# Moving vector-engine work and output products in a fused attention and feed-forward kernel

**Profiler page.** One profiled execution on the slowest core, in us unless ns is written; L12 is line 12 of the kernel. 1 busy time (PEld: TensorE's weight loads), 2 busy tenths in 40 slices (PEclk: granted clock), 3 DMA queues, 4 the chain that ended last, 5 costly groups with the idle time before them and its releaser, 6 DMA issues.

```text
span 1651.2 us, 46400 instructions; the slowest of 8 cores (1646.2 to 1651.2 us)
## 1 busy us (share of the span) xinstructions
PE 1570.1 (95%) x18007; PEld 616.6 (37%) x18007; DVE 888.6 (54%) x1453; ACT 1419.1 (86%) x1450; POOL 201.1 (12%) x280
## 2 busy tenths in 40 slices
PE   3869999999999999999999999888999999999999
PEld 2542243233234323323422432222334445445444
DVE  5864665654664675466566456422448453353353
ACT  5759999999999999999999999999995686676670
POOL 0231001100010000000000000004402102003200
PEclk9999999999999999999999999999999999999999
DMA  9724323333432433343243243256227528229923
GB/s 254 240 68 85 74 63 86 92 69 72 100 77 58 95 81 72 67 96 86 54 96 66 57 101 88 49 180 204 75 75 195 100 77 152 79 77 193 225 67 153
DMA packets 79316, 173.39 MB, mean 105 GB/s; under 512 B 9984, under 2 KB 33920, under 8 KB 78080
## 3 DMA queue, kind: packets, MB, share of 16 engines
q1 hardware_dynamic: 48960, 113.53, 21.4%
q0 software_dynamic: 30144, 56.90, 21.2%
HBM read 146.54 MB, written 33.03 MB: 109 GB/s over the span
## 4 chain that ended last, share of the span: by engine, by line
PE 81%; ACT 4%; DVE 3%; DVEq 2%; issue 2%; DMA 1%; ACTq 0%; SPq 0%
PE ps_m L1084 17%; PE ps_m L1067 17%; PE ps_x L295 17%; PE ps_m L896 10%; PE ps_m L926 10%; PE ps_m L1095 6%; ACT pp L1246 4%; PE ps_m L942 1%; PE ps_x L813 1%; DMA x2scr<-XT 1%; PE ps_x L290 1%; DVE wsum L1378 1%; DVEq L369 1%; DVEq L1347 1%; DVE prep L1372 0%
## 5 line engine op out<-in xcount | busy, mean ns | idle before, releaser
L1246 ACT ACTIVATE pp<-ps_m,biasM 128x1024 bf16<-128x1024 f32 x1024 | 1094.9, 1122 | 22.4 <-PE ps_m L1070 19.8
L1067 PE MATMUL ps_m<-qb,kb 64*128 64x512 bf16 x1024 | 394.9, 386 | 20.2 <-ACT pp L1246 14.0
L1084 PE MATMUL ps_m<-pp,vb 128*32 128x512 bf16 x4096 | 398.0, 389 | 0.6 <-DVE oraw L1278 0.5
L1070 PE MATMUL ps_m<-qb,kb 64*128 64x512 bf16 x1024 | 396.8, 388 | 0.0
L1067 PEld LDWEIGHTS ps_m<-qb,kb 64*128 64x128 bf16 x1024 | 94.5, 92 | 391.5 <-issue 391.2
L295 PE MATMUL ps_x<-XT,wqk 128*32 128x512 bf16 x2688 | 216.7, 383 | 5.7 <-DVE raw L330 5.7
L1095 PE MATMUL ps_m<-pp,mats 128*32 128x512 bf16 x2048 | 199.7, 380 | 0.0
L1084 PEld LDWEIGHTS ps_m<-pp,vb 128*32 128x32 bf16 x4096 | 99.9, 93 | 218.6 <-issue 218.5
L896 PE MATMUL ps_m<-prep,vb 128*128 128x512 bf16 x768 | 171.0, 379 | 0.0
L330 DVE TENSOR_SCALAR raw<-ps_x,cols 128x512 bf16<-128x512 f32 x89 | 66.7, 750 | 165.4 <-PE ps_x L295 164.5
L1576 POOL DMA_DIRECT2D prep<-qwT_in x96 | 50.8, 530 | 752.6 <-DVE prep L1348 752.6
(11 more groups left out here) (149 smaller groups left out, 1712.9 us busy)
## 6 DMA issues: line engine op xcount, KB each, us to landing
prep<-sT_in SPq DMA_DIRECT2D x96, 256.0 KB
XT<-rows_in POOLq DMA_DIRECT2D x48, 512.0 KB, 8.7
xt<-x_in SPq DMA_DIRECT2D x32, 512.0 KB, 7.8
prep<-qwT_in POOLq DMA_DIRECT2D x96, 128.0 KB, 4.3
w_bf<-wout SPq DMA_DIRECT2D x48, 256.0 KB, 4.4
swb<-raw SPq DMA_DIRECT2D x168, 64.0 KB, 2.3
XT<-x_in SPq DMA_DIRECT2D x16, 512.0 KB, 7.3
x2scr<-XT SPq DMA_DIRECT2D x16, 512.0 KB, 3.3
```

Of the source, the lines that this page charges most:

```text
L1067: t.matmul(ps_s[:, o0:o0 + 512], kb[0:64, k0:k0 + 128], qb_[0:64, q0:q0 + 512], start=True, stop=True, tile_position=(0, 0))
L1070: t.matmul(ps_s[:, o0 + 512:o0 + 1024], kb[64:128, k0:k0 + 128], qb_[64:128, q0:q0 + 512], start=True, stop=True, tile_position=(64, 0)).t ...
L1084: t.matmul(ps_o[32 * i:32 * i + 32, :], vb[:, v0 + 32 * i:v0 + 32 * i + 32], pp[:, h0:h0 + 512], start=(kt == 0), stop=(kt == 31), tile_po ...
L1246: s.activation(pp[:, (j % NPB) * 1024:(j % NPB) * 1024 + 1024], ps_s[:, (j % 2) * 1024:(j % 2) * 1024 + 1024], AF.Exp, bias=biasM[:, p % 2 ...
```

**Old kernel.**

| what | value |
|---|---|
| median of three runs | 1651.99 us |
| profiled execution, slowest core | 1652.82 us, span 1651.2 us |
| PE, ACT, DVE busy over the span | 95%, 86%, 54% |
| first step's exponential ends the first stage near | 122.2 us |
| granted TensorE clock, cores' mean | 0.992 to 0.996 |
| loads of 512 KB of x, issue to landing | 7.8 us |
| an output product behind attention (8 matmuls, one entry of the chain) | 1.85 us |
| DMA busy share, 0 to 20, 20 to 40, 40 to 60 us | 0.87, 0.99, 0.94 |

**Computes.**

```
q = rope((ln(x) @ Wq.T + bq)); k = rope((ln(x) @ Wk.T + bk)); v = ln(x) @ Wv.T + bv
attn = softmax(q @ k.T / sqrt(64));  x = x + (attn @ v) @ Wo.T + bo
w = (qweights / 7.5 - 1) * repeat(scale, 16)          # dequantised; the kernel adds lb @ la to it
h = ln(x)
for blk in range(3):
    y = gelu(ln(h @ w[2*blk].T + b + lora) * g + be)
    h = y @ w[2*blk+1].T + b + lora + h
out = x + h
```

**Patch.** Several pieces are changed at once. The 16 value evictions of the first stage are done by ScalarE, with a semaphore of their own. The rotation tables are loaded ahead of token group 26 and not ahead of group 14. The rotation of the third key group of pair 0 is done at the start of the second stage, and scores step 16 of pair 0 waits for it. In later pairs the last key group is rotated at step 53 and not 56. The centring of a prepared weight chunk (row mean subtracted), where its last use ends at a block's edge, is done at step 10 of the block and not at step 0. In the last pair nine output products are split: a part with the first seven of eight chunks (P), added to the residual, and a later use with the last chunk (F). The parts start at step 12, 20 products lie beside attention and 12 behind it. Two variance roots and the bias additions of GpSimd are placed at other steps. The part not shown passes the shifted semaphore counts on.

```
--- before.py
+++ after.py
@@ -31,23 +31,25 @@
 CUTS = (0, 2, 3, 5, 6, 8)
-OUT_CUTS = (0, 2, 4, 6, 8)
+PART = (0, 2, 3, 5, 6, 7)
+LAST = (7, 8)
 ONE = (0, 8)
...
     uses = [(0, "OB", 0, FIRST_CUTS), (5, "SEL", 0, ONE), (6, "OB", 1, CUTS)]
-    for q in range(1, 4):
-        s0 = 32 * q
-        if q > 1:
-            uses.append((s0, "O", 0, OUT_CUTS))
-        uses.append((s0 + 5, "SEL", 0, ONE))
-        if q > 1:
-            uses.append((s0 + 6, "O", 0, OUT_CUTS))
-            uses.append((s0 + 10, "O", 0, OUT_CUTS))
-        for n in (10, 14, 18, 22, 26)[q > 1:]:
-            uses.append((s0 + n, "O", 0, OUT_CUTS))
+    uses += [(12 + 5 * i, "P", i, PART) for i in range(4)]
+    uses += [(32, "P", 4, PART), (37, "SEL", 0, ONE), (38, "P", 5, PART), (43, "F", 0, LAST),
+             (44, "F", 1, LAST), (45, "P", 8, PART), (50, "F", 2, LAST), (51, "F", 3, LAST),
+             (52, "O", 6, CUTS), (57, "F", 4, LAST), (58, "F", 5, LAST), (59, "O", 7, CUTS)]
+    uses += [(64, "P", 9, PART), (69, "SEL", 0, ONE), (70, "P", 10, PART), (75, "F", 8, LAST),
+             (76, "F", 9, LAST), (77, "F", 10, LAST), (78, "O", 11, CUTS), (83, "O", 12, CUTS),
+             (88, "O", 13, CUTS)]
+    uses += [(96, "O", 14, CUTS), (101, "SEL", 0, ONE), (102, "O", 15, CUTS),
+             (107, "O", 16, CUTS), (112, "O", 17, CUTS), (117, "O", 18, CUTS),
+             (122, "O", 19, CUTS)]
     return uses
@@ -471,7 +474,7 @@
                             sy.dma_start(identf[:], identf_in).then_inc(c_id, 16)
-                        if g == 14:
+                        if g == 26:
                             sy.dma_start(ropC, ropeC).then_inc(c_rope, 16)
@@ -557,7 +566,10 @@
                             if u >= 4:
-                                t.wait_ge(aux_free, u - 3)
+                                if order[u - 4][1] == "V":
+                                    t.wait_ge(v1_free, freed(u - 4)[0])
+                                else:
+                                    t.wait_ge(aux_free, freed(u - 4)[1])
                             if kind == "N":
@@ -606,6 +625,12 @@
                                              AF.Identity).then_inc(x_t, 1)
+                        for u, (ko, kind, arg) in enumerate(order):
+                            if kind == "V" and ko + 2 == k:
+                                evict_v(s, arg, u)
+                    for u, (ko, kind, arg) in enumerate(order):
+                        if kind == "V" and ko + 2 >= 18:
+                            evict_v(s, arg, u)
                     bound_bias(s, 0)
@@ -641,8 +666,8 @@
                         if kind == "V":
-                            evict_proj(v, 0, kind, arg, u, ybank(u))
-                        elif kind == "N":
+                            return
+                        if kind == "N":
                             norm1_max(arg, u)
@@ -686,8 +711,6 @@
                             evict(kind, arg, u)
-                            if kind == "V" and arg == 13:
-                                rope("K", 2, 4)
                             if kind == "K" and arg == 7:
@@ -1057,6 +1080,8 @@
                             t.wait_ge(rope_done, 6 * (p + 1))
+                        if qk == 16 and p == 0:
+                            t.wait_ge(rope_done, 5)
                         if qk == 24 and p == 0:
...
@@ -1134,15 +1159,15 @@
                                      wo[:, f * 1024 + half * 512:f * 1024 + half * 512 + 512],
-                                     f == 0, f == 7)
-                        if f1 == 8:
+                                     first and f == f0, last and f == f1 - 1)
+                        if last:
                             ins.then_inc(aux_full, 1)
...
                         t.wait_ge(lab_ld[i % 2], 32 * (i // 2 + 1))
-                        t.wait_ge(aux_free, u - 1)
+                        t.wait_ge(aux_free, u - 1 - NV1)
                         strips(t, xbank(u), la[i % 2][:, c * 128:(c + 1) * 128],
@@ -1238,7 +1263,7 @@
                             s.wait_ge(bias_done, p + 1)
-                        if j in (896 + 64 + 20, 896 + 96 + 24):
+                        if j in (896 + 70, 896 + 112):
                             rstd2(s, 0 if j < 992 else 1)
@@ -1265,7 +1290,7 @@
                 ROPES = {(0, 18): ("K", 0, 0), (1, 2): ("K", 1, 1), (1, 12): ("K", 2, 2),
-                         (1, 24): ("K", 3, 3), (2, 10): ("Q", 0, 4), (2, 18): ("Q", 1, 5)}
+                         (1, 21): ("K", 3, 3), (2, 10): ("Q", 0, 4), (2, 18): ("Q", 1, 5)}
                 SQUARE = {0: 0, 1: 1, 2: 0, 3: 1, 4: 0, 5: 1}
@@ -1315,6 +1340,15 @@
                                         op1=ALU.mult).then_inc(hn_done, 1)
+                    def part_add(i, u):
+                        g, half = i // 2, i % 2
+                        c0 = g * 1024 + half * 512
+                        v.wait_ge(xb_done, g + 1)
+                        v.wait_ge(aux_full, u + 1)
+                        v.tensor_tensor(h[:, c0:c0 + 512], h[:, c0:c0 + 512], xbank(u),
+                                        ALU.add).then_inc(aux_free, 1)
@@ -1373,17 +1407,25 @@
                                 op1=ALU.add).then_inc(aux_free, 1)
-                            if half == 1:
-                                v.drain()
-                                v.reduce_sum(wsum[:, 0:1], Wf, axis=AX.X)
-                                v.drain()
-                                v.tensor_scalar(out=wsum[:, 1:2], in0=wsum[:, 0:1],
-                                                scalar1=-1.0 / D, scalar2=None, op0=ALU.mult)
-                                v.drain()
-                                v.tensor_scalar(out=wout[:, w0:w0 + 1024], in0=Wf,
-                                                scalar1=wsum[:, 1:2], scalar2=None,
-                                                op0=ALU.add).then_inc(w_done, 1)
+                    def w_center(unit):
+                        ci = unit // 2
+                        if ci // 8 % 2 == 1 or unit % 2 == 0:
+                            return
+                        w0 = (ci % 2) * 1024
+                        v.drain()
+                        v.reduce_sum(wsum[:, 0:1], Wf, axis=AX.X)
+                        v.drain()
+                        v.tensor_scalar(out=wsum[:, 1:2], in0=wsum[:, 0:1],
+                                        scalar1=-1.0 / D, scalar2=None, op0=ALU.mult)
+                        v.drain()
+                        v.tensor_scalar(out=wout[:, w0:w0 + 1024], in0=Wf,
+                                        scalar1=wsum[:, 1:2], scalar2=None,
+                                        op0=ALU.add).then_inc(w_done, 1)
+                    rope_a(v, 0, "K", 2, 4)
+                    rope_b(v, 0, "K", 2, 4, None)
                     rope_a(v, 0, "K", 3, 5)
@@ -1409,6 +1451,8 @@
                                     w_sum(arg, u)
+                                    if kt != 0:
+                                        w_center(arg)
                                 elif kind == "NK0":
@@ -1422,7 +1466,9 @@
                                     bias_out(arg, u)
-                                elif kind == "O":
+                                elif kind == "P":
+                                    part_add(arg, u)
+                                elif kind in ("F", "O"):
                                     out_add(arg, u)
@@ -1442,6 +1488,10 @@
                                 w_scale(row[3])
+                            if kt == 10 and j >= 32:
+                                edge = use_at(p, n - 11) if n > 10 else use_at(p - 1, 127)
+                                if edge is not None and edge[2] == "L":
+                                    w_center(edge[3])
                             if p < 7 and (n // 32, kt) in ROPES:
@@ -1552,6 +1602,10 @@
                                 blk_n += 1
+                            if kt == 10 and j >= 32:
+                                edge = use_at(p, n - 11) if n > 10 else use_at(p - 1, 127)
+                                if edge is not None and edge[2] == "L" and edge[3] % 2 == 1:
+                                    w_store(edge[3] // 2)
                             row = use_at(p, n)
@@ -1631,7 +1685,7 @@
                             c0 = g * 1024 + half * 512
-                            g_.wait_ge(exp_done, 896 + 20 + 5 * g + 2 * half)
+                            g_.wait_ge(exp_done, 896 + 14 + 5 * g + 2 * half)
                             ins = g_.tensor_tensor(h[:, c0:c0 + 512], h[:, c0:c0 + 512],
...
                         ins.then_inc(xb_done, 1)
```

More of the change, by code:

```diff
@@ L81, in make_plan @@
     n = sum(len(f) for f in first) + 8
-    plan, unit, out = [], 0, 0
+    plan, unit = [], 0
     for p in range(NPAIR):
@@ L90, in make_plan @@
                 unit += 1
-            if kind == "O":
-                arg = out
-                out += 1
             rows.append((s, len(cuts) - 1, kind, arg, n, cuts))
@@ L97, in make_plan @@
     assert unit == 96, unit
```

(37 more changed lines are left out.)

**Outcome.** Run time went up by 1.3%.

The changed kernel takes 1672.77 us in the median against 1651.99 us before; the ratio is 1.0126, 95% interval 1.0112 to 1.014. It is 1.3% slower, outside the range and on the side that was given 0.08.

A forecast was written before the change was run, and what follows sets the result against it. VectorE was taken to bound the first stage and TensorE attention, with idle TensorE time to fill in the last pair. Gains of 4 + 4 + 3 + 1.8, about 12 us, gave 1640 us, range 1632 to 1649.

The forecast's parts named there:

- the side that was given 0.08: Whole kernel: chance 0.08 of coming out slower, against 0.83 for faster by over 0.2% and 0.09 for within 0.2%.
- The rotation: Attention: moving the rotation to step 53 gains 4 of 8 us that TensorE waited for key eviction and squares.
- The tables: First stage: later table load may make VectorE wait some 5 us; the stage still gains 4 us net.
- the evictions: First stage: about six value evictions before the last statistics leave VectorE, 4 us gained.
- the last chain: First stage, chain leading to the bias: moved rotation and the evictions behind it shorten it by 3 to 4 us.
- The last pair: Last pair: split parts fill idle TensorE time at steps 12 to 31 and thin out the rest, 3 us gained.
- One product fewer behind attention: Behind attention: one output product fewer, 1.85 us in the table, gains about 1.8 us.
- Late centring: Attention, at the blocks' edges: the later centring adds little; no size given.
- The four terms: Gains summed: 4 us first stage, 4 attention, 3 last pair, 1.8 behind attention, given as about 12 us.
- The strongest way to a slower kernel: VectorE waits 10 us or more for tables, TensorE 5 us in last pair, other gains halved: near 1657 us.

**Why the prediction was wrong.**

The main cause of the measured outcome is the rotation of each pair's last key group, which moved from step 56 to step 53. With that alone put back the changed kernel takes 1652.81 us and not 1672.77; with that alone added to the kernel before, it takes 1671.98 us. The second cause is the later load of the rotation tables: with that alone put back the kernel takes 1660.65 us. With both put back it takes 1641.60 us, 9.1 us below the 1650.73 us that the kernel before took in the same series.

**The rotation, forecast as a gain of 4 us: wrong in sign.** I priced two waits of TensorE, 5.7 us for evictions of keys and 2.2 us for squares, as if both stood at this rotation, and took the move to relieve them. Their places in the trace before say otherwise: 5.2 of the 5.7 us stood at step 40 of a pair and the rest at step 26, and only the 2.2 us, at step 63, stood just behind the rotation. In pair 0, before, the wait of 1.50 us and the rotation are 23 us apart:

```profile
167.80 0.61 PE L295 MATMUL ps_x<-XT,wqk 128*32 128x512 bf16 x8 [1.50 <-DVE raw L330]
...
190.83 0.68 DVE L361 TENSOR_TENSOR swb<-swb,rop 128x1024 bf16<-128x1024 bf16 x1
```

I also looked at how much work stood beside the rotation and not at when its own input is there. The keys' halves are swapped by four copies that are issued in 2.43 us after the last key eviction and land later; in pair 0 the rotation could start at 192.11 us, 7.3 us after the start of that eviction. Step 53 is only four steps behind the eviction, about 4.3 us at the 17.1 us that 16 undisturbed steps take. So VectorE waited up to 5.1 us in each of seven pairs. VectorE is busy 53% of the span, and by that share alone it had room for such waits. But the eviction of a query projection stood behind the waiting rotation in its program: in pair 0 the projection's matmuls ended near 191.2 us and the eviction began at 194.87 us, behind the rotation. Steps 48 to 64 of the seven pairs took 140.8 us in sum and not 124.3, TensorE's waits for such evictions rose from 5.7 to 18.1 us, and with the rotation behind the eviction, at step 55, the sum was 123.8 us again. The loss differs from core to core, as these steps took 137.2 to 145.7 us, and the kernel's time is that of the slowest core. Putting the rotation back gives 20.0 us in time and 17.2 us in the cores' mean of these steps.

**The tables, forecast as a VectorE wait of some 5 us inside a net gain of 4 us for the first stage: the wait was under-sized, and the gains beside it were over-sized.** The issue was placed rightly, at 59.52 us. The wait was 14.2 us: the two tables of 1 MB each were issued at 59.52 and 60.22 us, as VectorE became ready for them at 59.1 us, and landed 9.9 and 13.0 us later. The forecast named no landing time, though the trace before had the same loads. The second table, before (the last number is us from issue to landing):

```profile
rop<-ropeS SPq DMA_DIRECT2D x1, 1024.0 KB, 12.5
```

After:

```profile
rop<-ropeS SPq DMA_DIRECT2D x1, 1024.0 KB, 13.0
```

By the row of before an issue at 56 to 60 us puts the rotation at 68.5 to 72.5 us (an estimate). A wait of 5 us from the old start at 63.83 us fits only the early end of this, and the issue came at the late end. Another 4.7 us of the wait came in because VectorE, on the slowest cores, was ready that much earlier than before. The tables now stand in the issuing queue behind the load of token group 25, which waits until group 17 has been normalised, and the rotation came in the very next round. The x loads did arrive earlier, as argued: over the cores VectorE was ready for its first rotation at 62.9 us before, at 61.1 us with the value evictions gone and the tables loaded early, and at 59.1 us in the changed kernel. On the slowest core it then stood until 73.36 us, 9.5 us behind, and the rest of the stage won back 3.3 us, so that the first exponential was 6.2 us late. The gains were counted as 4 us for the evictions and 3 to 4 us for the last chain, 7 to 8 us together; with the early load, and so without the wait, the stage gained 5.1 us, and no run separates the two. The page "DMA: Bandwidth & Descriptors" of the Trainium skill, in its rules for kernel authors, advises to issue a DMA early, compute, and wait on its semaphore late; the trace agrees, with a first exponential at 116.3 us for the early issue and 127.6 us for the late one.

**The last pair, forecast as 3 us: right in sign, and under-sized.** It takes 136.4 us and not 142.1, a gain of 5.7 us with one product more in it. Steps 12 to 31, which hold parts of products now, are 1.2 us longer, and the steps behind them 7.0 us shorter. No run changed the parts alone, so their share and that of the new places of the other products stay open.

**One product fewer behind attention, forecast as 1.8 us: wrong.** The part from the last exponential to the end grew by 2.2 us. A product's length was the wrong measure, as TensorE waits there for VectorE: with both causes put back 4.8 us for an addition and the reciprocals of the last block, against 2.1 us before. The last product beside attention completes a token group now, and its addition and statistics stand ahead of the copy and the reciprocals. This is read from the traces; no run changed it alone.

**Late centring, forecast as little: right in sum.** In sum over pairs 0 to 6, steps 32 to 48, behind a block's edge, get 3.5 us shorter, but with the rotation at step 56 steps 0 to 16 and 96 to 112 get 1.0 and 1.2 us longer. With the rotation there, pairs 0 to 6 take 974.4 us against 975.2, 0.8 us less, and TensorE's waits for key and query evictions, 5.7 us before, are 3.9 us. No run undid the centring alone, so this split is read from the traces only.

**The sum.** The four terms 4, 4, 3 and 1.8 make 12.8 us and not about 12, which changes nothing. With both causes put back the kernel's 1641.60 us lie in the forecast range of 1632 to 1649 us, but by other terms: 5.0 us in the first stage, 1.0 in pairs 0 to 6, 5.7 in the last pair and a loss of 1.4 behind attention.

**The strongest way to a slower kernel**, forecast at 1657 us, named the tables at 10 us or more, which happened, and TensorE waiting for the first attention outputs in the last pair, which didn't, as that pair gained 5.7 us. It named neither the rotation nor its copies, the larger part of the loss.

**What to carry to other kernels.**

An instruction that waits for a DMA on an in-order engine should stand behind every operation whose data is ready and whose buffer another engine wants: here two steps in the order, 53 against 55, were worth 19 us of 1673, and the waiting instruction itself began at most 0.7 us earlier. Before a wait is priced as a gain, look up at which step it stands. Before an operation is moved forward in a schedule, read the time of its input's landing, from the end of the producer through issue to arrival, and not only the load of its own engine. A load that frees bandwidth when moved back must still be issued its own landing time, under the traffic of that moment, ahead of its first use.

**What the runs showed of the hardware.**

While all engines waited for the tables, TensorE's granted clock fell. Windows of the changed kernel:

```profile
56.00:60.00 4.00, 3.48 (x38) 2.80 (x37) 2.98 (x6) 3.93 (x7) 3.08 (x4) 1.00 0.85 226
60.00:74.00 14.00, 3.35 (x23) 2.03 (x21) 0.64 (x2) 6.38 (x9) 0.00 (x0) 0.71 0.97 287
74.00:78.00 4.00, 1.66 (x13) 1.25 (x14) 3.85 (x8) 0.00 (x0) 0.00 (x0) 0.50 0.08 31
78.00:90.00 12.00, 10.74 (x91) 7.37 (x90) 10.64 (x23) 9.02 (x13) 2.64 (x5) 0.93 0.35 102
```

TensorE had been busy 3.35 of 14 us, and in the next stretch it was granted 0.50, the lower level of 1.2 GHz, and then 0.93 in the mean of the stretch to 90 us. With both causes undone, 60 to 80 us showed 1.00. The kernel before had 0.91 there. At 76.89 us, at the lower level, 16 transposes of the changed kernel took 1.89 us, and at 82.98 us 16 of them took 1.07 us. So a wait of VectorE is paid for a second time, in slower matmuls behind it, though in this stage that part is not separated from the rest.

The two table loads took 9.9 and 13.0 us to land while the DMA engines were busy 0.97 of the time and moved 287 GB/s. Before, issued at 30.91 and 31.39 us with the engines at 0.99 from 20 to 40 us, they took 9.3 and 12.5 us. The half-swap copies of 64 KB each within SBUF landed in 2.4 us in the median, but the last of the four ahead of this rotation took 2.2 to 4.8 us in the seven pairs, and the four are issued one behind the other in 2.43 us or more. They kept VectorE waiting up to 5.1 us. A median from issue to landing says little of the copy that decides.
